# Attention and FFN kernel: new orders in the attention stage, and the value bias added to x by GpSimd

## The edit

- The bias matmul on PE and the splitting of the bias on VectorE go. GpSimd adds the bias row to x, group by group, in the iteration after the group was normalised; the residual waits for it.
- The mask terms are made after the first negated mean of x, not before it.
- The sums of |w| move from ScalarE (activation with a running sum) to VectorE (a reduction).
- The ternary passes are spread over iterations 3 to 7 and iteration 16, one pass each, and stand before h's variance and the keeping of candidates.
- The stage `largest` gets a lag of its own, 6: `absolute` moves to the end of ScalarE's list, PE's `abs_transpose` to the next iteration, and `largest` before `h_moments` on VectorE. The pipeline is one iteration deeper. The last part of the search of h goes behind the last `h_norm`.

```diff
-X_STATS, PROJECT, SOFTMAX, ATTEND, H_NORM, H_FEATURES = range(6)
-LARGEST = H_FEATURES
+X_STATS, PROJECT, SOFTMAX, ATTEND, H_NORM, H_FEATURES, LARGEST = range(7)
@@ GpSimd
+            def add_value_bias(g):
+                if isinstance(g, int) and g == 0:
+                    pool.wait_ge(bv_in, 16)
+                wait_apart(pool, xhat_ready, g + 1, pool_went_on)
+                x_g = per_batch(group(x_sb, g))
+                pool.tensor_tensor(x_g, x_g, over_batches(bv_row, E), ALU.add).then_inc(biased, 1)
...
-            def ternary_sides(n):
...
+            def ternary_below(n):
+                pool.tensor_scalar(w_low[:, n * HID:(n + 1) * HID], (w1_nat, w2_nat)[n], neg_half[:, n:n + 1], 1.0, ALU.is_lt, ALU.mult).then_inc(w_sides_ready, 1)
+            def ternary_above(n):
+                pool.tensor_scalar(w_high[:, n * HID:(n + 1) * HID], (w1_nat, w2_nat)[n], half[:, n:n + 1], 1.0, ALU.is_gt, ALU.mult).then_inc(w_sides_ready, 1)
...
                     scales_of(i, r)
+                if runs(i - PROJECT):
+                    add_value_bias(i - PROJECT)
+                # i == 3: ternary_bounds(), ternary_below(0)
+                # i == 4: ternary_above(0);  i == 5: ternary(0)
+                # i == 6: ternary_below(1);  i == 7: ternary_above(1)
+                # i == NG: ternary(1)
                 if runs(i - ATTEND):
                     h_variance(i - ATTEND, (r + ATTEND) % 2)
                 if runs(i - LARGEST):
                     keep_candidates(i - LARGEST, (r + LARGEST) % 2)
-                # after them: i == 3: ternary_bounds(), ternary_sides(0)
-                # i == 4: ternary(0);  i == 5: ternary_sides(1);  i == 6: ternary(1)
@@ ScalarE
-            def weight_means():
...
-                for stage, lag in ((ctxT_copy, PROJECT), (exps, SOFTMAX), (hT_affine, H_FEATURES), (absolute, H_FEATURES), (xT_copy, PROJECT),
-                                   (k_copy, PROJECT), (pT_copy, SOFTMAX), (x_norm, X_STATS), (v_copy, PROJECT)):
+                for stage, lag in ((ctxT_copy, PROJECT), (exps, SOFTMAX), (hT_affine, H_FEATURES), (xT_copy, PROJECT), (k_copy, PROJECT),
+                                   (pT_copy, SOFTMAX), (x_norm, X_STATS), (v_copy, PROJECT), (absolute, H_FEATURES)):
-                    if isinstance(i, int) and i == 2 and stage is k_copy:
-                        weight_means()
@@ VectorE
-            def value_bias():
...
             def residual(g, r):
+                wait_apart(dve, biased, g + 1, dve_went_on)
...
+            def weight_sums():
+                dve.wait_ge(ffn_in, 32)
+                for n, w in enumerate((w1_nat, w2_nat)):
+                    dve.tensor_reduce(w_sums[:, n:n + 1], w[:, :], AXIS_X, ALU.add, apply_absolute_value=True).then_inc(w_abs, 1)
...
-                                   (negate_mean, X_STATS), (h_norm, H_NORM), (h_moments, ATTEND), (largest, LARGEST)):
+                                   (negate_mean, X_STATS), (h_norm, H_NORM), (largest, LARGEST), (h_moments, ATTEND)):
-                    if i == 0 and stage is x_moments:
-                        value_bias()
+                    if i == 0 and stage is negate_mean:
                         mask_terms()
+                    if i == 2 and stage is negate_mean:
+                        weight_sums()
-                    if i == NG + 2 and stage is largest:
+                    if i == NG + 3 and stage is h_norm:
                         search_h_near(Q1, step1)
@@ TensorE
-                if isinstance(g, int) and g == 0:
-                    pe.wait_ge(bv_ready, 3)
-                rows = SPLIT_ROWS[-1] + 1
-                pe.matmul(PR1[0:S2, :], ones_bf[0:rows, 0:S2], bv_split[0:rows, :], start=True, stop=False)
                 for j in range(G):
-                    last = pe.matmul(..., start=False, stop=(j == G - 1))
+                    last = pe.matmul(..., start=True, stop=True)
...
-                                   (k_project, PROJECT), (p_transpose, SOFTMAX), (v_project, PROJECT), (abs_transpose, H_FEATURES), (score, PROJECT)):
+                                   (abs_transpose, LARGEST), (k_project, PROJECT), (p_transpose, SOFTMAX), (v_project, PROJECT), (score, PROJECT)):
```

More of the change, by code:

```diff
@@ L70 @@
 MOST2 = 2040.0
-X_STATS, PROJECT, SOFTMAX, ATTEND, H_NORM, H_FEATURES = range(6)
-LARGEST = H_FEATURES
+X_STATS, PROJECT, SOFTMAX, ATTEND, H_NORM, H_FEATURES, LARGEST = range(7)
 VAR_X, VAR_H = E * LN_EPS, E * LN_EPS * LN_EPS / (1.0 + LN_EPS)
 G_SCALE = math.sqrt(E / (1.0 + LN_EPS))
-SPLIT_ROWS = (0, 32, 64)
 DEPTH = LARGEST
@@ L177, in build @@
         bias_k = carve(P, (1,))
-        bv_row, bv_rest, bv_parts = carve(P, (E,)), carve(P, (2 * E,)), carve(P, (2 * E,)).bitcast(BF16)
-        bv_split = carve(P, (GT // 2,)).bitcast(BF16)
+        bv_row = carve(P, (E,))
         g_in, g_col, b_col = carve(P, (1,)), sb("g_col", [P, 1]), sb("b_col", [P, 1])
@@ L240, in build @@
         dve_went_on, pool_went_on, act_went_on = sem("dve_went_on"), sem("pool_went_on"), sem("act_went_on")
-        mask_ready, bv_step, wq_step, w_full, w_ready = sem("mask_ready"), sem("bv_step"), sem("wq_step"), sem("w_full"), sem("w_ready")
-        bv_ready, g_ready, neg_mean_ready = sem("bv_ready"), sem("g_ready"), sem("neg_mean_ready")
+        mask_ready, wq_step, w_full, w_ready = sem("mask_ready"), sem("wq_step"), sem("w_full"), sem("w_ready")
+        biased, g_ready, neg_mean_ready = sem("biased"), sem("g_ready"), sem("neg_mean_ready")
         x_stats, h_stats, var_ready, rstd_ready, xhat_ready, hhat_ready = (sem(n) for n in ("x_stats", "h_stats", "var_ready", "rstd_ready", "xhat_ready", "hhat_ready"))
@@ L449, in phase_a @@
                     scales_of(i, r)
+                if runs(i - PROJECT):
+                    add_value_bias(i - PROJECT)
+                if isinstance(i, int) and i == 3:
+                    ternary_bounds()
+                    ternary_below(0)
+                if isinstance(i, int) and i == 4:
+                    ternary_above(0)
+                if isinstance(i, int) and i == 5:
+                    ternary(0)
+                if isinstance(i, int) and i == 6:
+                    ternary_below(1)
+                if isinstance(i, int) and i == 7:
+                    ternary_above(1)
+                if isinstance(i, int) and i == NG:
+                    ternary(1)
                 if runs(i - ATTEND):
@@ L453, in phase_a @@
                     keep_candidates(i - LARGEST, (r + LARGEST) % 2)
-                if not isinstance(i, int):
-                    return
-                if i == 2:
+                if isinstance(i, int) and i == 2:
                     pool.wait_ge(vec_in, 32)
@@ L459, in phase_a @@
                     search_tables()
[L460 to L468, removed]
             pipeline(pool, phase_a)
@@ L908, in phase_a @@
                         continue
-                    if i == 0 and stage is x_moments:
-                        value_bias()
+                    if i == 0 and stage is negate_mean:
                         mask_terms()
+                    if i == 2 and stage is negate_mean:
+                        weight_sums()
                     if i == 3 and stage is centre:
                         gammas()
-                    if i == NG and stage is largest:
+                    if i == NG and stage is h_moments:
                         dve.wait_ge(tables, 11)
@@ L917, in phase_a @@
                         first_probe(Q1, step1, 0, cand1, PROBED1[0], rank_h)
-                    if i == NG + 1 and stage is largest:
+                    if i == NG + 1 and stage is h_moments:
                         dve.wait_ge(cand1_ready, PROBED1[1])
                         second_probe(Q1, step1, 0, cand1, PROBED1[1], rank_h, MARGIN1)
-                    if i == NG + 2 and stage is largest:
+                    if i == NG + 3 and stage is h_norm:
                         search_h_near(Q1, step1)
@@ L1135, in v_project @@
                 wait(pe, hT_out, g + 1 + PROJECT - H_FEATURES)
-                if isinstance(g, int) and g == 0:
-                    pe.wait_ge(bv_ready, 3)
-                rows = SPLIT_ROWS[-1] + 1
-                pe.matmul(PR1[0:S2, :], ones_bf[0:rows, 0:S2], bv_split[0:rows, :], start=True, stop=False)
                 for j in range(G):
-                    last = pe.matmul(PR1[0:S2, j * E:(j + 1) * E], ctxT[r][:, j * S2:(j + 1) * S2], wvT[:, :], start=False, stop=(j == G - 1))
+                    last = pe.matmul(PR1[0:S2, j * E:(j + 1) * E], ctxT[r][:, j * S2:(j + 1) * S2], wvT[:, :], start=True, stop=True)
                 last.then_inc(v_full, 1)
@@ L1192, in phase_a @@
             def phase_a(i, r):
-                for stage, lag in ((ctx_transpose, PROJECT), (attend, ATTEND), (h_transpose, H_FEATURES), (x_transpose, PROJECT), (k_project, PROJECT),
-                                   (p_transpose, SOFTMAX), (v_project, PROJECT), (abs_transpose, H_FEATURES), (score, PROJECT)):
```

(2 more changed lines are left out.)

## The computation

```python
# x: (64, 128, 128), ctx: (64, 77, 128), mask: (128, 77), all f32
n = layernorm(x)
q = n @ Wq.T + bq;  k = ctx @ Wk.T + bk;  v = ctx @ Wv.T + bv
s = where(mask, -1e9, q @ k.T / sqrt(128))
x = x + softmax(s) @ v
h = layernorm(layernorm(x)) * ln_g + ln_b
# qlinear(a, w): a quantised to int8 by the 99.5% quantile of |a|,
# w to -1, 0, 1 times gamma = mean|w| + 1e-5 (round(w / gamma), clipped)
x = x + qlinear(gelu(qlinear(h, w1)), w2)      # w1: (512, 128), w2: (128, 512)
```

## Where the time went without the edit

| | |
|---|---|
| time, median of 3 | 242.8 us (242.03 to 243.71) |
| profiled execution, its own time | 241.52 us |
| its span in the trace | 239.7 us |
| PE busy | 169.2 us (71%) |
| DVE busy | 194.6 us (81%) |
| ACT busy | 173.1 us (72%) |
| POOL busy | 69.0 us (29%) |

### Profiler output for the unedited kernel

One profiled execution on the slowest core, in us unless ns is written; L12 is line 12 of the kernel. 1 busy time (PEld: TensorE's weight loads), 2 busy tenths in 40 slices (PEclk: granted clock), 3 DMA queues, 4 the chain that ended last, 5 costly groups with the idle time before them and its releaser, 6 DMA issues.

```text
span 239.7 us, 4800 instructions
## 1 busy us (share of the span) xinstructions
PE 169.2 (71%) x1237; PEld 125.3 (52%) x1237; DVE 194.6 (81%) x691; ACT 173.1 (72%) x280; POOL 69.0 (29%) x141
## 2 busy tenths in 40 slices
PE   7199979789999999997544348777778401087672
PEld 7187968668888888886423212111112101085562
DVE  1535668489989898988967879999999998769993
ACT  3369958677999999995541039999999652299990
POOL 4152765653333333322310021444443000000000
PEclk9779999979999999999855559999999955559997
DMA  4833331112222200000000000000000000014574
GB/s 110 233 88 103 88 95 44 56 44 73 71 70 70 70 26 26 0 4 0 0 0 0 1 0 0 4 0 0 0 0 0 0 0 0 1 44 142 167 207 143
DMA packets 23982, 11.88 MB, mean 50 GB/s; under 512 B 1504, under 2 KB 23840, under 8 KB 23968
## 3 DMA queue, kind: packets, MB, share of 16 engines
q1 hardware_dynamic: 23968, 11.71, 17.0%
HBM read 7.52 MB, written 4.19 MB: 49 GB/s over the span
## 4 chain that ended last, share of the span: by engine, by line
DVE 38%; PE 21%; ACT 19%; issue 9%; POOL 7%; ACTq 2%; DMA 1%; SPq 1%; DVEq 0%; POOLq 0%
DVE top L1000 15%; DVE junk L737 6%; ACT u_all L631 5%; ACT junk L631 5%; ACT h L563 4%; PE ps L1141 3%; PE ps L1110 3%; DVE h L716 2%; PE ps L1152 2%; POOL h L405 2%; PE ps L1131 2%; ACT h L537 2%; PE ps L1160 2%; DVE h L726 2%; POOL h L437 2%
## 5 line engine op out<-in xcount | busy, mean ns | idle before, releaser
L1000 DVE MAX8 top<-ps 128x8 f16<-128x172 f32 (+1 forms) x180 | 43.9, 323 | 0.1
L607 ACT ACTIVATE h<-ps,deq 128x1024 f32 (+1 forms) x32 | 34.6, 1165 | 2.0 <-PE ps L1263 2.0
L563 ACT ACTIVATE h<-x_sb,h 128x127 f32<-128x127 f32 (+1 forms) x64 | 26.2, 485 | 7.1 <-DVE h L684 7.1
L405 POOL TENSOR_TENSOR h<-h,minus_half 128x8 f32<-128x8 f32 (+1 forms) x20 | 27.8, 1389 | 2.0 <-POOL h L392 0.3
L674 DVE BATCH_NORM_STATS2 h<-x_sb 128x6 f32<-128x256 f32 (+1 forms) x64 | 23.9, 418 | 4.4 <-DMA x_sb<-in_x 4.4
L1285 PE MATMUL ps<-w12T,h2q 128*128 128x128 bf16 x256 | 19.4, 239 | 9.9 <-DVE h2q L1056 9.8
L1256 PE MATMUL ps<-w12T,hq 128*128 128x512 bf16 x64 | 20.1, 397 | 8.0 <-DVE top L1000 4.8
L1263 PE MATMUL ps<-hq,w12T 128*128 128x512 bf16 x64 | 19.9, 395 | 6.1 <-ACT h L607 5.7
L1285 PEld LDWEIGHTS ps<-w12T,h2q 128*128 128x128 bf16 x256 | 16.9, 108 | 12.3 <-DVE h2q L1056 5.9
L592 ACT ACTIVATE u_all<-h,round_up,s_quant 128x512 f32 (+1 forms) x15 | 12.5, 847 | 13.4 <-DVE s_quant L977 13.4
L726 DVE MAX8 h<-ps 128x8 f32<-128x128 f32 x64 | 14.2, 284 | 6.6 <-PE ps L1126 6.6
(11 more groups left out here) (193 smaller groups left out, 383.5 us busy)
## 6 DMA issues: line engine op xcount, KB each, us to landing
x_sb<-in_x SPq DMA_DIRECT2D x16, 256.0 KB, 2.9
out_x<-x_sb SPq DMA_DIRECT2D x16, 256.0 KB, 2.3
h<-in_ctx SPq DMA_DIRECT2D x16, 154.0 KB
h<-in_L_ffn_w SPq DMA_DIRECT2D x2, 256.0 KB, 4.4
h<-in_L_xattn_Wk SPq DMA_DIRECT2D x1, 64.0 KB, 2.7
h<-in_L_xattn_Wv SPq DMA_DIRECT2D x1, 64.0 KB, 2.6
h<-in_L_xattn_Wq SPq DMA_DIRECT2D x1, 64.0 KB, 2.7
h<-in_L_xattn_bv SPq DMA_DIRECT2D x1, 64.0 KB, 3.4
```

Source lines behind the costliest of these rows:

```text
L405: pool.tensor_tensor(rstd[r][:, cols], var[r][:, cols], minus_half[:, cols], ALU.pow).then_inc(rstd_ready, 1)
L563: last = act.activation(x_hat[r][:, j * E:j * E + E - 1], group(x_sb, g, j, 1)[:, 0:E - 1], ACT.Identity, scale=rstd[r][:, j:j + 1], bias= ...
L607: act.activation(h2[:, bass.ds(c * (KB * GT) + k * (2 * GT), 2 * GT)], ps[:, 4 + 2 * k:6 + 2 * k, :].rearrange("p a b -> p (a b)"), ACT.Ge ...
L1000: last = dve.max(dst[:, at:at + TOP], ps[:, 2 * k:2 * k + 2, n:HID:SEG2])
```

## On the chip

The kernel now needs 0.77% more time.

The change makes the kernel slower by 0.8%: 244.58 us (median of 8, 244.39 to 245.16) against 242.54 us before (8 runs), a ratio of 1.0077 with a 95% interval of 1.0047 to 1.0107. The profiled execution took 245.16 us, its span is 243.4 us. The forecast was 233.5 us.

A forecast was written before the change was run, and what follows sets the result against it. PE was taken as tightest in the attention stage, with ScalarE and VectorE the bound after the change. Gains of 2.5 + 4 + 3 + 1 = 10.5 us, less 1 us for overlap, gave 233.5 us, range 229 to 238.5.

The forecast's parts named there:

- the strongest way to a slower kernel: GpSimd additions slow VectorE's shared-data work or delay scales, 0.5 us or more over sixteen groups, early gains lost: 246 us; chance 0.04.
- The steady period: Attention stage's steady groups: bias matmul off PE, period 5.75 us, 0.25 to 0.3 less, over some nine groups: 2.5 us.
- The start: First normalisation of x, at 10.38 us behind VectorE's bias splitting: with the mean first, about 3 us come off.
- The ternary passes: GpSimd's weight comparisons: one pass per group before h's variance hides under VectorE's work, giving back 4 us.
- The tail: Between 118.5 and 128 us: search behind the last normalisation of h overlaps the last transposes, gaining 1 us.

## Looking back

### Why the prediction was wrong

The forecast was 233.5 us and faster; measured were 244.58 us and 0.8% slower.

**The main cause: the addition on GpSimd holds up VectorE, and VectorE then bounds the stage.** The forecast priced the addition at 1.26 us of GpSimd's free time and counted nothing for VectorE; this is the step that failed. The addition took 1.27 us, so its size was right. But it starts as GpSimd's scales end, and so does VectorE's negated mean, a two-operand operation on 128x4 in SBUF, and that goes from 0.154 to 1.21 us (medians): it ends when the addition ends. The sixteen take 18.1 us instead of about 2.5 us; VectorE's busy time rises from 194.6 to 211.0 us. With the addition left out the changed kernel took 229.31 us, 15.3 us less. By the two traces, 6.8 us of this lie ahead of the negated mean of the ninth group, 6.9 us in the seven periods behind it (6.54 against 5.56 us) and 2.0 us in the tail. With the addition kept and merely delayed until VectorE's normalisation of h was done, it took 237.95 us, the negated mean 0.15 us, VectorE's busy time was 193.0 us and the steady period 5.58 us: in the steady groups the hold is the whole cost. With the ternary passes also put ahead of the addition it took 234.19 us. Of the 4.9 us left to the kernel without the addition, 4.5 us lie in the first eight groups, where GpSimd also has the ternary passes; why was not tested.

Contention with VectorE stood in the forecast, as the strongest way to a slower kernel, at 0.5 us or more a group, 246 us in all, with a chance of 4% for slower. That the period grew by 0.54 us over the kernel before is a near match partly by luck: the addition cost 0.98 us a group, and the rest of the change hid half of it. The other half of that case, early gains lost to input transfers, did not come: at the ninth group the kernel was still 4.48 us ahead. What would have raised the chance was to ask, for each new GpSimd operation, what it stands behind and which VectorE operation starts on the same event.

The Trainium skill states this contention in "SBUF — State Buffer": by its section "Who interferes with whom" a VectorE instruction with two inputs in SBUF contends with a GpSimd instruction that reads SBUF, and by its section "Summary: rules for kernel authors" the second one to issue "fully blocks" until the first finishes. The trace agrees for the additions (1.20 us for an operation of 0.15 us, started 0.10 us after the addition), and for the operations that the rule leaves out: beside an addition `largest`, which reads PSUM, took its usual 0.88 us, and the moments, with one SBUF input, 1.41 us.

The other terms are not why the kernel became slower. They were forecast at 10.5 us together; without the addition the kernel is 13.1 us below the kernel before (229.31 against 242.38 us in the same rounds). (The forecast's sum, taken from its 242.8 us, gives 233.3 us and not 233.5.)

**The steady period: about the right size without the collision, the wrong bound, and lost.** The forecast had 5.75 us from 6.0, because the bias matmul of 0.41 us leaves PE, and VectorE and ScalarE as the next bound. Two groups of three kernels (length, then busy us of PE, PEld, VectorE, ScalarE and GpSimd, with the instructions in brackets, TensorE's granted clock, DMA share, GB/s): the changed kernel, the changed kernel without the addition, and the changed kernel with the old orders and lag and the delayed addition:

```profile
66.91:80.02 13.11, 11.91 (x95) 10.16 (x94) 12.63 (x42) 10.86 (x25) 7.01 (x11) 1.00 0.22 64
...
63.64:74.76 11.12, 11.03 (x97) 10.32 (x95) 10.65 (x42) 10.68 (x25) 4.48 (x8) 1.00 0.19 55
...
73.52:85.61 12.09, 11.52 (x96) 10.28 (x95) 10.86 (x41) 11.00 (x25) 7.07 (x10) 1.00 0.22 65
```

The granted clock is full in all three. In the changed kernel VectorE is busy 12.63 of 13.11 us, with the held time counted. Without the addition the period is 5.56 us and PE is busy 11.03 of 11.12 us; the chain of work that ended last, from 58 to 86 us, is PE alone:

```profile
by line: PE ps L1141 16.7%; PE ps L1122 15.6%; PE ps L1133 15.2%; PE ps L1095 11.1%; PE ps L1116 10.2%; PE ps L1087 8.6%; PE ps L1102 7.8%; PE ps L1111 7.8%; PE ps L1080 4.8%; PE ps L1130 2.3%; issue 0.6%
```

So PE stays the bound there, and not VectorE or ScalarE. Nor does taking the matmul away shorten the period by itself: with the old orders, the matmul gone and the addition out of VectorE's way, the last six negated means are 6.04 us apart, and 6.03 us in the kernel before. (Over the last eight it is 5.91 against 6.00 us.) With the new orders, in which `largest` no longer waits for PE's transposes of the same iteration, they are 5.57 us apart. What the new orders would bring with the matmul still in place wasn't tried. As PE is full in them, an estimate is 5.56 + 0.41 = 5.97 us: the gain probably needs both edits, and that is not shown.

**The start: right, somewhat better.** Predicted were 3 us. The first normalisation of x starts at 6.85 instead of 10.38 us, 3.5 us earlier, and the negated mean ahead of it 4.05 us earlier (6.08 instead of 10.13 us).

**The ternary passes: the gain lost, and not shown by itself.** Predicted were 4 us. At the ninth group the lead is 4.48 us, of which 4.05 us are the start: nearly nothing remained. Without the addition the lead there is 11.3 us, so the spreading, together with the new orders and the matmul's leaving, was worth up to 7 us. What the spreading is worth alone was not measured.

**The tail: the wrong sign.** Predicted was a gain of 1 us, with the added pipeline step as a dependent chain that existed already. The time from the negated mean of the last group to the last `largest` rose by 3.75 us (26.45 to 30.20 us). From the last normalisation of h on it is 7.96 instead of 5.04 us, since with the longer lag two groups' transposes of |h| follow one another through one PSUM tile, behind a `largest` that waits for the search. The step missed was that a stage one iteration later leaves one more group to drain. The lag and the orders cost 1.2 us here, net of what the moved search gives back: 30.20 against 29.02 us with the addition as changed, 27.74 against 26.59 us with it delayed. The addition where the change put it costs about 2 us more: with it left out the stretch is 28.17 us. The remaining half microsecond is open.

### What to carry to other kernels

Idle time on GpSimd is not free for work that reads SBUF: look at what VectorE does in the microsecond after the event that releases it, and put the GpSimd operation beside VectorE work that was not held here: `largest`, which reads PSUM, and the moments. One SBUF operand is no safe sign, as the normalisation has one and is held (below). An operation whose duration jumps to that of another engine's, with the same end, is waiting, though the profile calls it busy. And a pipeline lag costs in the drain whatever it gains per iteration: count the groups left behind the last common stage, and the buffers that they pass through.

### What the runs showed of the hardware beyond that

- VectorE's f32 `tensor_scalar` from SBUF to SBUF, with one tensor operand, is held too: the four of a normalisation took 2.57 instead of 1.11 us in the changed kernel at 105.40 us, beside an addition (104.86 to 106.14 us) and the last ternary step (106.09 to 107.37 us).
- Not every GpSimd pass holds VectorE to its end. The ternary comparisons take 2.0 us for 128x512, against 0.70 us for a multiply and add of the same form. In the kernel without the addition a comparison ran from 24.38 to 26.40 us; a negated mean inside it took 0.37 us, and the four of the normalisation 1.47 instead of 1.11 us (L441 the comparison, L662 the negated mean, L695 the normalisation). Here the summary of the Trainium skill's "SBUF — State Buffer", by which the second waits until the first finishes, and the measurement differ, and the measurement decides:

```profile
24.38 2.02 POOL L441 TENSOR_SCALAR h<-h,half 128x512 f32<-128x512 f32 x1
...
24.72 0.37 DVE L662 SCALAR_TENSOR_TENSOR h<-h 128x4 f32<-128x4 f32 x1
...
25.01 1.47 DVE L695 TENSOR_SCALAR h<-x_sb,h 128x128 f32<-128x128 f32 x4
```

Why these passes are slow and let VectorE through stays open.
